# First attention: VectorE's statistics of a tile four batches on, moved between dependent instructions

**Profiler page.** How to read it: one execution, slowest core, us unless ns; L and a number is a source line. 1 busy time by engine, 2 the same in 40 slices (tenths; PEclk the granted TensorE clock), 3 DMA queues, 4 the chain that set the end, 5 groups by cost and what they waited for, 6 DMA issues and landing times. The chain is left out here.

```text
span 1456.4 us, 34544 instructions
## 1 busy us (share of the span) xinstructions
PE 1336.6 (92%) x11261; PEld 1150.6 (79%) x11261; DVE 1125.3 (77%) x1950; ACT 1039.6 (71%) x2690; POOL 371.5 (26%) x640
## 2 busy tenths in 40 slices
PE   5988888999999899995999998999998779999996
PEld 3655655778887688994888888888887669999996
DVE  6988887989678794874777776777776568898985
ACT  4888877575499875734777776777776257888884
POOL 5555552000001100020111111111211124545452
PEclk9999999999999999998999999999998679999998
DMA  9311252474288987453123232423420356111110
GB/s 278 102 37 36 62 181 85 160 270 149 94 263 278 296 290 253 148 183 125 63 84 127 89 107 82 127 90 104 146 81 16 129 213 241 58 47 53 51 43 7
DMA packets 103738, 191.02 MB, mean 131 GB/s; under 512 B 12964, under 2 KB 68161, under 8 KB 98884
## 3 DMA queue, kind: packets, MB, share of 16 engines
q1 hardware_dynamic: 90656, 151.85, 31.1%
q0 software_dynamic: 10320, 33.57, 8.0%
q10 hardware_dynamic: 2644, 4.09, 0.9%
HBM read 124.17 MB, written 68.03 MB: 132 GB/s over the span
## 5 line engine op out<-in xcount | busy, mean ns | idle before, releaser
L2130 ACT ACTIVATE c_w_raw<-c_ps_score,c_neg_max 128x128 f32<-128x128 f32 x512 | 182.9, 387 | 51.3 <-DVE c_neg_max L1993 50.6
L2501 PE MATMUL d_ps_hT<-d_zT,d_w_tile 128*128 128x128 f32 x1248 | 147.9, 278 | 2.2 <-DVE d_zT L2608 2.2
L2501 PEld LDWEIGHTS d_ps_hT<-d_zT,d_w_tile 128*128 128x128 f32 x1248 | 144.7, 194 | 2.8 <-DVE d_zT L2608 2.8
L2514 PE MATMUL d_ps_y<-d_w_parts,d_hT 128*128 128x256 f32 x936 | 121.8, 287 | 1.8 <-DVE d_res L2639 1.8
L2674 ACT ACTIVATE d_h<-d_ps_hT,d_b1T 128x128 f32<-128x128 f32 x312 | 88.4, 366 | 40.1 <-PE d_ps_hT L2501 40.1
L2514 PEld LDWEIGHTS d_ps_y<-d_w_parts,d_hT 128*128 128x128 f32 x936 | 114.6, 191 | 2.0 <-DVE d_res L2639 2.0
L2130 ACT ACTIVATION_READ_ACCUMULATOR c_w_raw<-c_ps_score,c_neg_max 128x1 f32 x512 | 116.1, 227 | 0.0
L1873 PE MATMUL c_ps_proj<-c_xnT,ahead_wq 128*128 128x256 f32 x768 | 108.2, 292 | 0.0
L2627 DVE TENSOR_TENSOR d_w_parts<-d_w,d_w_parts 128x1024 fp32r<-128x1024 f32 x78 | 95.3, 1222 | 12.1 <-ACT d_w_parts L2686 12.1
L1993 DVE TENSOR_REDUCE c_neg_max<-c_ps_score 128x4 f32<-128x512 f32 x128 | 82.5, 687 | 26.0 <-PE c_ps_score L1841 26.0
L1917 PE MATMUL c_ps_aux<-c_wo,c_attnT 128*128 128x256 f32 x768 | 101.6, 291 | 0.0
(11 more groups left out here) (319 smaller groups left out, 3504.0 us busy)
## 6 DMA issues: line engine op xcount, KB each, us to landing
keys_scratch<-b_out SPq DMA_DIRECT2D x64, 256.0 KB, 4.1
values_scratch<-b_out SPq DMA_DIRECT2D x64, 256.0 KB, 3.4
d_w<-w_in SPq DMA_DIRECT2D x16, 1024.0 KB, 7.0
ahead_kT<-keys_scratch SPq DMA_DIRECT2D x15, 1024.0 KB, 6.1
split_scratch<-b_split SPq DMA_DIRECT2D x12, 1024.0 KB, 5.2
c_v_more<-values_scratch SPq DMA_DIRECT2D x24, 512.0 KB, 4.3
a_w<-w_in SPq DMA_DIRECT2D x64, 128.0 KB, 2.6
b_ctx_high<-split_scratch POOLq DMA_DIRECT2D x16, 512.0 KB, 5.2
```

The lines of the kernel that those rows point to most:

```text
L2130: last = act.activation(prob[:, n, j, :], ps_score[:, n % 2, j, :], ACT.Exp, bias=neg_max[:, n, j:j + 1], accum_out=row_sum[:, n, j:j + 1])
L2501: last = pe.matmul(ps_hT[:, f, :], w1_tile[:, half, k, n * P:(n + 1) * P], zT[:, s, k, :], start=(k == 0), stop=(k == ND - 1))
L2514: last = pe.matmul(ps_y[:, 0:D], hT[:, s, a, f, :], w2_parts[:, half, b, n, :], start=(f == 0 and (a, b) == PARTS[0]), stop=(f == FB - 1 a ...
```

**Timings so far.**

| what | before |
|---|---|
| median of 3 runs | 1458.99 us |
| profiled execution, its own time | 1458.14 us |
| span of its trace | 1456.4 us |
| busy over the span: PE, DVE, ACT, POOL | 92%, 77%, 71%, 26% |
| stretch 121 to 149 us (first attention): PE, DVE, ACT, POOL busy | 24.62, 24.50, 22.82, 13.87 of 28.00 us |
| granted clock of TensorE in that stretch | 1.00 |
| row maximum, one half (L514) | 128x1024 elements, 1209 ns mean |
| bn_stats of the new sum (L535), of the tile ahead (L584), mean, 100 to 200 us | 427, 428 ns |
| aggregation (L538, L587), mean | 182, 182 ns |

**Computes.**

```python
x = x + _L0_xattn_ref(_layernorm(x, axis=-1), ctx_1024, ctx_1024, mask)   # 16 heads of 16
x = x + _L0_ffn_ref(_layernorm(x, axis=-1), w_gate, w_up, w_down)          # begins with act_qdq, which needs max|x|
x = x + _L1_xattn_ref(_layernorm(x, axis=-1), ctx_1024, ctx_1024, ...)
x = x + _L1_ffn_ref(_layernorm(x, axis=-1), ...)
...
scores = jnp.einsum('bhqd,bhkd->bhqk', qh, kh) / jnp.sqrt(jnp.float32(hd))
scores = scores + mask[:, None, :, :].astype(scores.dtype) * NEG_INF
probs = jax.nn.softmax(scores, axis=-1)
out = jnp.einsum('bhqk,bhkd->bhqd', probs, vh)
```

**Change tried.**

`divide` is split into `invert` (the reciprocal) and `divide` (the product), `deviation` into `deviation` (bn_stats) and `aggregate`, `normalise` into `normalise` and `largest`, and `statistics_ahead` into bn_stats and `aggregate_ahead`. In a step VectorE's order is now: maxima, subtraction, copies (odd steps), reciprocal, bn_stats of tile b+4, product, normalise, aggregation of tile b+4, largest absolute value, bn_stats of the new sum, its aggregation. Before it was: reciprocal, product, normalise, largest, bn_stats of the new sum, its aggregation, bn_stats of tile b+4, its aggregation. The instructions, their operands and the waits are the same.

```diff
--- before.py
+++ after.py
@@ -521,9 +521,11 @@
                                       row_max[:, 1, :].unsqueeze(2).to_broadcast([P, HALF, P]),
                                       ALU.subtract).then_inc(shifted, 1)
 
-                def divide(b, s):
+                def invert(b, s):
                     dve.wait_ge(out_turned, b + 1)
                     dve.reciprocal(inv_sum[:, s, :].unsqueeze(2), out_heads[:, :, HD0:HD0 + 1]).then_inc(inv_done, 1)
+
+                def divide(b, s):
                     dve.wait_ge(inv_done, b + 1)
                     dve.tensor_tensor(attn[:, s], out_heads[:, :, 0:HD0],
                                       inv_sum[:, s, :].unsqueeze(2).to_broadcast([P, NH, HD0]),
@@ -533,6 +535,8 @@
                     dve.wait_ge(stats0_done, 8)
                     dve.wait_ge(x1_ready, b + 1)
                     dve.bn_stats(stats1[:, s, :], x_sb[:, b, :]).then_inc(stats1_done, 1)
+
+                def aggregate(b, s):
                     dve.wait_ge(stats0_done, 8)
                     dve.wait_ge(stats1_done, b + 1)
                     dve.bn_aggr(mv1[:, s, :], stats1[:, s, :]).then_inc(mv1_done, 1)
@@ -543,6 +547,8 @@
                         dve.wait_ge(qy_done, b + 5)
                     dve.tensor_scalar(y[:, s, :], x_sb[:, b, :], mv1[:, s, 0:1], rstd1[:, s, :],
                                       ALU.subtract, ALU.mult).then_inc(y_ready, 1)
+
+                def largest(b, s):
                     dve.wait_ge(y_ready, b + 1)
                     dve.tensor_reduce(ymax[:, bass.ds(b, 1)], y[:, s, :], AX_X, ALU.max, apply_absolute_value=True)\
                        .then_inc(y_max_done, 1)
@@ -557,7 +563,10 @@
                     if inside(g, 6, NB + 5):
                         dve.tensor_copy(yT[:, :, bass.ds((g - 6) * P, P)], ps_qy[:, 1]).then_inc(yT_ready, 1)
 
-                def step(b, s):
+
+
+                def step(b, s, u):
+                    ahead = inside(b, UN, NB - UN - 1)
                     if inside(b, 0, NB - 1):
                         maximum(b, 0)
                         maximum(b, 1)
@@ -565,11 +574,20 @@
                     if s == 1:
                         copy_qy(b + 2, s)
                     if inside(b, 2, NB + 1):
+                        invert(b - 2, s)
+                    if ahead:
+                        statistics_ahead(b, u)
+                    if inside(b, 2, NB + 1):
                         divide(b - 2, s)
                     if inside(b, 3, NB + 2):
                         normalise(b - 3, 1 - s)
+                    if ahead:
+                        aggregate_ahead(b, u)
+                    if inside(b, 3, NB + 2):
+                        largest(b - 3, 1 - s)
                     if inside(b, 2, NB + 1):
                         deviation(b - 2, s)
+                        aggregate(b - 2, s)
 
                 def statistics(first, end):
                     for b in range(first, end):
@@ -582,6 +600,8 @@
                     dve.wait_ge(stats0_done, 8)
                     dve.wait_ge(q_centred, b + 1)
                     dve.bn_stats(stats_next[:], x_sb[:, b + 4, :]).then_inc(ahead_done, 1)
+
+                def aggregate_ahead(b, u):
                     dve.wait_ge(stats0_done, 8)
                     dve.wait_ge(ahead_done, b - 3)
                     dve.bn_aggr(mv_next[:, u, :], stats_next[:]).then_inc(mv0_done, 1)
@@ -609,22 +629,19 @@
                 dve.wait_ge(x_loaded[1], 16)
                 statistics(2, 4)
                 for b in range(2 * UN):
-                    step(b, b % 2)
+                    step(b, b % 2, b % UN)
                     if b == 0:
                         statistics(4, 8)
                     if b == UN - 1:
                         for c in range(2, 5):
                             dve.wait_ge(x_loaded[c], 16)
-                    if b >= UN:
-                        statistics_ahead(b, b % UN)
                 with dve.Fori(2, NB // UN - 1) as i:
                     for u in range(UN):
-                        step(UN * i + u, u % 2)
-                        statistics_ahead(UN * i + u, u)
+                        step(UN * i + u, u % 2, u)
                 dve.wait_ge(b1_loaded, 16)
                 dve.tensor_scalar(b1T[:], b1T[:], 0.0, None, ALU.max).then_inc(relu_b1_ready, 1)
                 for b in range(NB - UN, NB + 4):
-                    step(b, b % 2)
+                    step(b, b % 2, b % UN)
 
             @block.scalar
             def _(act):
```

**Predicted.** VectorE was taken to bound the first attention's 24 steps: 0.63 to 0.74 less 0.3 to 0.4, about 0.35 us per step, 8.4 us in all. With 8 us taken off: 1451 us, range 1445 to 1457.5.

**Effect.** The kernel needs nearly the same time, 0.45% less.

| | before | after |
|---|---|---|
| median of 20 runs each | 1459.03 us | 1452.20 us |
| ratio, 95% interval | | 0.9955 [0.9944, 0.9967] |
| span of the profiled execution | 1456.4 us | 1451.8 us |
| busy PE, DVE, ACT, POOL | 92%, 77%, 71%, 26% | 92%, 77%, 72%, 26% |
| VectorE from the subtraction (L520) of step 4 to that of step 27 | 165.34 us | 153.85 us |

The change makes the kernel 6.8 us faster, 0.45%. The last two rows, from the starts of L520 in the two timelines (43.83, 209.17, 235.76 before; 45.55, 199.40, 230.70 after), show two things of opposite sign: 11.5 us gained in the steps with the moved statistics, 4.7 us given back right behind them. Together 6.8 us, as much as the medians differ. (The two profiled executions themselves differ by 4.6 us, since in the one of the changed kernel step 4 began 1.7 us later.)

A forecast was written before the change was run, and what follows sets the result against it.

The forecast's parts named there:

- Faster by over 0.5%: Whole kernel: the outcome given chance 0.52, against 0.4 for within 0.5% and 0.08 for slower by over 0.5%.
- VectorE sets the pace: First attention, batches 4 to 27: VectorE busy 24.50 of 28 us; scores end 0.69 us before VectorE turns to them.
- What leaves the end of the step, 0.63 to 0.74 us: Step end: moving the statistics of tile b+4 away saves 0.63 us, perhaps 0.1 us more from their lagging start.
- The aggregation ahead was taken to cost nothing: Tile b+4's small aggregation falls into the gap between normalisation and largest value and the wait for GpSimd's residual: no cost.
- what the statistics ahead cost between reciprocal and product: BATCH_NORM_STATS2 between reciprocal and division delays the division by 0.3 to 0.4 us; two independent neighbours start 0.34 us apart.
- the scores to leave only just room for the gain in even steps: TensorE's scores leave 0.69 us of room, in even steps only just enough, so 8 us is taken off.
- later stages should simply start earlier: Stages behind the 24 changed steps were expected to start earlier, with no loss counted there.
- The way to the other side: ScalarE and TensorE chain releases the next step; later division lengthens it 0.34 us a step, about 1467 us; slower: 0.08.

**Why the time came out in the predicted range, though two steps of the prediction missed.**

The prediction was 1451 us, from 1445 to 1457.5; 1452.20 us was measured, 6.8 us or 0.45% less than before, ratio 0.9955 [0.9944, 0.9967]. Faster by over 0.5% was held the likeliest of the three cases, at 0.52; the median lies just inside the case of within 0.5%, which had 0.4. The total was within 1.2 us by luck: a gain sized too small (8 us, where it was 12.2) met a loss that was not foreseen (5.4 us).

**The main cause.** In the 24 steps with the moved statistics VectorE, which sets the pace of the first attention, needs 0.53 us less a step (29.03 us for four steps before, 26.92 after), because an instruction put between two dependent ones fills a gap that VectorE had stood idle in: with the four statistics instructions interleaved at their old place, and nothing else changed, a step took 0.43 us less. Left alone, this is worth 12.2 us: so much shorter was the first attention when the second batch of 24 weight loads was issued behind the last key loads (1444.17 us in all, ratio 0.9887 [0.9861, 0.9913]), a move that gave nothing in the kernel before (ratio 0.9996 [0.9978, 1.0015]). In the changed kernel 5.4 us of the 12.2 were given back, because SyncE's queue, with two batches of 24 weight loads ahead of the keys of batch 28, takes 35.7 us from the first of these loads in step 22 to the scores that need the keys, in whatever time the steps run. TensorE waited 3.26 us for the keys and then ran at half its clock for nearly 7 us. What was left is 6.8 us.

**VectorE sets the pace: right.** It was busy 24.50 of 28 us before, and in the step that was read the scores were ready 0.69 us before VectorE turned to them. A shorter VectorE step made a shorter step of the whole pipeline, with one small exception: in the even steps in the middle of a turn the step fell to 6.45 us and not 6.32, because the reciprocal then waits for the turned outputs from TensorE: in step 14 these end at 113.47 and the reciprocal starts at 113.50, 1.30 us after the subtraction, where it is 1.14 in the other even steps.

**What leaves the end of the step, 0.63 to 0.74 us: right, at its upper end.** From the statistics of the new sum to the next maximum 1.37 us became 0.63, 0.74 less. The aggregation ahead was taken to cost nothing in its new place, and did: it lies whole in the gap between normalisation and largest value (0.55 us before and after), and from the product to the statistics of the new sum is 1.56 us as before (1.57), set by the residual on GpSimd.

**The step that was sized wrong: what the statistics ahead cost between reciprocal and product.** The prediction took 0.3 to 0.4 us, the distance of two independent instructions. But the product had stood 0.28 to 0.29 us behind a reciprocal that it needs, and part of that was a gap that the new instruction fills: the distance grew to 0.55 us in even steps and 0.45 in odd ones, a cost of 0.26 and 0.17 us. So a step gained about 0.53 and not 0.35 us, and the 24 steps 12.2 and not 8.4 us. The prediction had also taken the scores to leave only just room for the gain in even steps; they left it, but for the 0.13 us in the middle of a turn.

**The step that failed: "later stages should simply start earlier".** The prediction looked at the engines that compute and not at the queue that feeds them. TensorE had waited 0.50 us for the keys of batch 28 already before the change, which cost the step nothing (7.59 us with this wait and, with the weight loads moved back, without it) but was a sign that SyncE's queue was just at its limit there. After it the wait was 3.26 us. The same 24 transfers with a quarter of the bytes took the same 11.41 us of SyncE's time and left a wait of 3.19 us, so it was the issuing and not the bandwidth. Behind the wait TensorE ran at a granted clock of 0.50 (1.2 GHz) for nearly 7 us. The step with the wait took 10.48 us where it takes 6.98 without it, and the next one 8.15 where it takes 6.15; of these 5.5 us some 2.6 are the clock, an estimate from the run with the quarter transfers, in which it was low for half as long behind nearly the same wait and the two steps took 1.3 us less. The Trainium skill, DMA: Bandwidth & Descriptors, Rules for kernel authors, says that spreading transfers over several issuing engines doesn't add bandwidth and only saves the sequencer's issue time. No run here had another engine issue the weights. But what held the keys back here was this issue time, 34 us of it in a row, and then the 1.7 us until the last keys had landed.

**The way to the other side**, a chain through ScalarE and TensorE that makes the steps longer, did not come: every stretch from one subtraction to the next from step 4 to step 27 became shorter, and the one behind step 27 became longer by the wait for keys. The 0.13 us in the middle of a turn are all that the trace of the changed kernel shows of it.

**The place or the interleaving.** Each alone gives most of a step's gain: the whole pair ahead of the statistics of the new sum, with nothing interleaved, 0.36 us a step (1453.18 us, ratio 0.9966 [0.9949, 0.9983]); the four statistics instructions interleaved at their old place 0.43 us a step (1451.18 us, ratio 0.9936 [0.9916, 0.9956]). The first fills the wait for GpSimd, the second the gaps between dependent instructions. The 0.53 us of the change come out of such gaps alone, as its wait for GpSimd is 0.26 us long as before; a kernel that fills both was not tried.

What stays open: by the medians the changed kernel gained 8.0 us from the later weight loads and by the timelines of the first attention 5.4. The rest, 2.6 us, may be the spread of the runs: the later loads had six, from 1440.66 to 1447.90 us, and behind step 31 the profiled executions differ by up to 7 us between kernels whose code there is the same. Nor is it tested what part of the 35.7 us another order of SyncE's transfers, or another engine for them, would save.

**What to carry to other kernels.**

An in-order engine that sets the pace gains from an independent instruction put behind one whose result the next needs; count the gain as the gap that it fills, start to start, and not as the instruction's length. Before you bank a gain in a pipelined loop, follow the queues that load ahead of it: a wait of half a microsecond on a load, at one place, warns that the next microsecond gained may end there. Count the transfers that an issuing queue must send before the ones that are needed first, and put bulk loads with a late use behind them.

**What the runs showed of the hardware.**

- SyncE needed 0.47 to 0.48 us for each weight transfer, of 128 KB (11.40 us for 24) or of 32 KB (11.41 us for 24) alike, and 0.63 us for each of the key transfers of 32 KB (5.00 us for 8). It was not always so quick: issued behind the last keys, the 24 of 128 KB took 13.60 us, and after the change the last eight keys took 5.90 us.
- On VectorE two independent instructions on 128x256 elements start 0.32 to 0.34 us apart, each shown with 0.40 to 0.43 us. An aggregation that needs the statistics just ahead of it starts 0.53 us behind them (102.27 to 102.80); the interleaving, with the same waits on semaphores but one instruction between, took 0.42 us off such a group of four. The Trainium skill, VectorE: DVE Perf Modes, The DRAIN you can't avoid, states that a semaphore after each of a chain of copies costs nothing extra over one behind the last. No run here leaves the semaphores out. The instructions 0.34 us apart signal one each too; what costs about 0.2 us more here is a wait on the instruction directly ahead (0.53 against 0.34).
- A stop of TensorE for 3.26 us was followed by a granted clock of 0.50 for nearly 7 us, where the stretch before had 1.00; behind one of 3.19 us, in another kernel, it was low for 3.4 us. In the first the clock fell 0.6 us before the stop was over, in the second 1.2 us behind its end, by windows of 1 us.
